# Other steps for the set-up and output products inside a pipelined attention loop

### What does this kernel compute?

```
x: (2, 1024, 128) float32, 16 heads of 8
Q = (x @ W_k.T) split into heads
squared_dist = |Q_s|^2 - 2 Q_s.Q_t + |Q_t|^2
attn = softmax(-squared_dist / sqrt(8))
context_q = attn @ Q
attn_out = (context_q @ merged(W_k, W_v)) / sqrt(8)
return attn_out @ W_o.T
```

### What was edited?

The projections for the next unit are issued in steps 5 and 10 of a unit instead of 4 and 9, the norm products in steps 7 and 12 instead of 5 and 10. The heads product stays in step 2. Batch 0's two output products move from steps 0 and 12 of unit 4 to step 1 of unit 4 and step 1 of unit 5. On VectorE the addition of the second goes with it to unit 5, and the division for batch 0's second half moves from between the two halves of the sides to the end of unit 4. The number and size of all instructions stay as they are.

```diff
-        HEADS_AT, PROJ_AT, NORM_AT = 2, (4, 9), (5, 10)
+        HEADS_AT, PROJ_AT, NORM_AT = 2, (5, 10), (7, 12)
...
-                    if u == GROUPS and i in (0, 12):
-                        out1_pe(pe, 0, i // 12, 7)
+                    if GROUPS <= u <= GROUPS + 1 and i == 1:
+                        out1_pe(pe, 0, u - GROUPS, 7)
...
-                if u == GROUPS:
-                    out1_dve(dve, 0, 0, 7, 1)
+                if GROUPS <= u <= GROUPS + 1:
+                    out1_dve(dve, 0, u - GROUPS, 7, 1)
                 if u < NB1 - 1:
                     prep1_dve(dve, u + 1)
                     values1_dve(dve, u + 1)
                     sides1_dve(dve, u + 1, 0, 7)
-                if u == GROUPS:
-                    norm1_dve(dve, 0, 1)
                 store1_dve(dve, u, 0)
                 if u < NB1 - 1:
                     sides1_dve(dve, u + 1, 1, 7)
                 if u == GROUPS:
-                    out1_dve(dve, 0, 1, 7, 1)
+                    norm1_dve(dve, 0, 1)
```

### Where does the old version spend its time?

The page is one execution under the profiler, slowest core; times in us unless marked ns, Lnnn a source line. Parts: engine busy times, 40 slices in busy tenths (PEclk is TensorE's granted clock), DMA queues, the critical chain, the costliest instruction groups (busy, mean ns, idle before and its releaser), DMA issues.

```text
span 1097.4 us, 18772 instructions
## 1 busy us (share of the span) xinstructions
PE 1004.7 (92%) x6927; PEld 596.8 (54%) x6927; DVE 700.0 (64%) x1454; ACT 707.4 (64%) x1031; POOL 556.2 (51%) x482
## 2 busy tenths in 40 slices
PE   4789999999999999999467999999998399999997
PEld 3456666666666666665353222233222277888786
DVE  6777777777777767773463223353122589999998
ACT  3356656666666656665224999999998376666564
POOL 2267877777787778778100000000000157887885
PEclk9899999999999999999768999999999689999999
DMA  2000000000000001100000000000000003121211
GB/s 94 8 9 9 8 9 1 9 8 9 8 9 8 8 8 19 40 1 1 1 1 3 9 12 13 10 9 13 13 8 9 4 1 118 58 94 60 77 39 39
DMA packets 24927, 23.52 MB, mean 21 GB/s; under 512 B 17612, under 2 KB 20316, under 8 KB 23820
## 3 DMA queue, kind: packets, MB, share of 16 engines
q1 hardware_dynamic: 24844, 22.42, 7.2%
HBM read 19.20 MB, written 1.11 MB: 19 GB/s over the span
## 4 chain that ended last, share of the span: by engine, by line
PE 66%; DVE 18%; issue 9%; ACT 3%; SPq 1%; POOL 1%; DMA 1%; DVEq 0%; ACTq 0%; POOLq 0%
PE banks L470 11%; PE banks L1054 10%; PE banks L1042 7%; DVE big L1359 5%; PE banks L338 5%; PE banks L395 4%; PE banks L444 4%; PE banks L478 3%; PE banks L489 3%; PE banks L450 3%; PE banks L448 3%; PE banks L446 3%; PE banks L421 2%; ACT prob L570 2%; PE banks L994 2%
## 5 line engine op out<-in xcount | busy, mean ns | idle before, releaser
L773 POOL TENSOR_TENSOR pacc<-pacc,prob 128x1024 f32<-128x1024 f32 (+3 forms) x160 | 274.7, 1717 | 58.4 <-ACT prob L570 46.8
L1063 ACT ACTIVATE prob<-banks 128x1024 f32<-128x1024 f32 x256 | 238.7, 1099 | 21.4 <-PE banks L1042 21.4
L570 ACT ACTIVATE prob<-banks 128x1024 f32<-128x1024 f32 (+1 forms) x160 | 150.4, 941 | 132.3 <-PE banks L450 128.0
L1392 POOL TENSOR_TENSOR big<-prob,big 128x512 fp32r<-128x512 f32 x108 | 165.1, 1548 | 59.7 <-ACT big L1342 33.0
L470 PE MATMUL banks<-prob,v 128*64 128x512 f32 (+3 forms) x768 | 142.7, 493 | 0.6 <-DVE zz L697 0.3
L1348 ACT ACTIVATE prob<-banks,w 128x512 f32<-128x512 f32 x144 | 94.4, 685 | 71.5 <-PE banks L1310 71.3
L1008 POOL TENSOR_TENSOR wqkv<-wqkv 64x512 f32<-64x512 f32 x8 | 8.3, 1032 | 258.0 <-DVE wqkv L1004 258.0
L1054 PE MATMUL banks<-prob,v 128*32 128x512 f32 x1024 | 137.1, 608 | 0.8 <-DVE pacc L1071 0.3
L1042 PE MATMUL banks<-big 32*128 32x512 f32 x512 | 108.9, 512 | 6.7 <-DVE big L1029 5.8
L1330 PE MATMUL banks<-big 128*128 128x512 f32 x432 | 106.7, 393 | 4.4 <-POOL big L1392 4.4
L1042 PEld LDWEIGHTS banks<-big 32*128 32x128 f32 x512 | 46.1, 185 | 116.5 <-ACT prob L1063 81.0
(11 more groups left out here) (221 smaller groups left out, 1704.5 us busy)
## 6 DMA issues: line engine op xcount, KB each, us to landing
prob<-gate_rows SPq DMA_DIRECT2D x8, 1024.0 KB, 4.7
w<-in_experts SPq DMA_DIRECT2D x9, 514.0 KB, 3.6
wqkv<-in_wqkv SPq DMA_DIRECT2D x16, 193.0 KB, 2.4
x<-in_x SPq DMA_DIRECT2D x4, 256.0 KB, 4.0
zz<-pacc SPq DMA_DIRECT2D x64, 16.0 KB
wpr<-pacc SPq DMA_DIRECT2D x64, 16.0 KB
out<-x SPq DMA_DIRECT2D x4, 256.0 KB, 2.3
wpr<-in_wpr SPq DMA_DIRECT2D x1, 512.0 KB, 6.0
```

The lines of the kernel that those rows point to most:

```text
L570: act.activation(pr[:, g % NRING, :, 0:wd], banks[:, 2 * (j % 2):2 * (j % 2) + 2, 0:wd], ACT.Exp, scale=SCALE0).then_inc(s_exp, 1)
L773: pool.tensor_tensor(pacc[:, half, :, o:BLK], pacc[:, half, :, o:BLK], p_[:, :, at:at + wd], ALU.add).then_inc(s_padd, 1)
L1063: act.activation(prob[:, n % NP1, :], banks[:, 2 * (n % 3):2 * (n % 3) + 2, :].rearrange("p b c -> p (b c)"), ACT.Exp, scale=2 * SCALE1).t ...
L1392: pool.tensor_tensor(act2[1][:, tb % 2, i, :], hid[:, tb % 2, i, :], act2[0][:, tb % 2, i, :], ALU.subtract).then_inc(s_hlP, 1)
```

### What were the times without the change?

| | |
|---|---|
| median of 3 runs | 1101.64 us (1101.56 to 1103.21) |
| profiled execution: its own time | 1099.16 us |
| profiled execution: span | 1097.4 us |
| TensorE busy | 1004.7 us (92%) |
| VectorE busy | 700.0 us (64%) |
| ScalarE busy | 707.4 us (64%) |
| mean granted TensorE clock | 0.961 |
| TensorE / ScalarE busy in 655 to 687 us of the span | 31.93 / 30.41 us |

### Did it help?

The edit hardly moved the run time (-0.25%).

The changed kernel takes 1100.05 us (median of 20 runs, 1097.45 to 1103.08), the kernel before in the same measurements 1102.16 us (20 runs, 1098.83 to 1108.18). The medians differ by 2.11 us. The ratio with its interval is formed from the single runs and not from the two medians: it is 0.9975, with a 95% interval of 0.9964 to 0.9986, which is about 2.8 us faster, somewhere between 1.5 and 4.0 us.

What follows compares the result with a forecast made beforehand. ScalarE's exponentials were taken as the limit, with TensorE keeping only a small lead. Set-up products gain 3.1 us and output products 0.3 us, together 3.4 us, so 1101.64 becomes about 1098.3 us, range 1096.2 to 1100.8.

Steps and rivals of the forecast that it cites:

- a gain of 3.4 us: Whole kernel: 3.1 us from the set-up products plus 0.3 us net from batch 0's output products; chance of faster 0.72.
- A norm product with a free step ahead of it costs 0.24 us instead of 0.46 us: Each norm product, twice a unit in seven units: finds one step's gain of TensorE, saving 0.22 us each time.
- The projection still meets the full lead and still costs about 0.44 us: Both projections of each unit, moved to steps 5 and 10: cost in ScalarE idle time unchanged at about 0.44 us.
- the predicted 3.1 us: Set-up products: 0.22 us saved twice a unit, in seven units, all of it on the path.
- About a microsecond of room in each place: VectorE's sides before the step 10 projection and the next unit's first scores: about a microsecond spare, so delay unlikely.
- the strongest way to end slower: VectorE's late sides hold step 10's projection or next scores, 0.7 us in each of seven units: 1103.5 us; held unlikely.
- In steps 1 of units 4 and 5 both inputs should be ready, which returns 0.70 us: Batch 0's two output products: their waits for VectorE, 0.31 and 0.39 us, should vanish, returning 0.70 us.
- Each then stands directly before the heads product ...: about 0.2 us lost each: Batch 0's output products in step 1: no time to recover before the heads product, about 0.2 us lost each.
- the 0.3 us: Batch 0's two output products: net gain, 0.70 us of waits returned less about 0.2 us lost each.

### Why was the prediction right in direction and too large in the loop?

**The main cause.** The kernel became faster (ratio 0.9975, interval 0.9964 to 0.9986) because a free step now lies between each projection and its norm product. ScalarE's exponentials pace this loop at 0.915 us each, and TensorE needs 1.61 us for a step that takes ScalarE 1.83 us. So TensorE gains 0.22 us a step, up to the small lead over ScalarE that the three pairs of score banks allow, and an added product uses this lead up. Back to back, the projection and the norm product each left ScalarE short, by 0.44 and 0.46 us; with one free step between them the norm product costs 0.24 us. Put back next to each other in the changed kernel (steps 5, 6, 10, 11), they make the loop 254.17 us, against 251.92 us as changed and 253.76 us before, and the whole time falls back to that of the kernel before (ratio 1.0011, interval 0.9992 to 1.0030). Taken one after another in this order, the parts of the change are: batch 0's output products moved alone, 253.76 to 252.91 us; then all four set-up products one step later without a free step, 254.17 us, a loss of 1.26 us; then the free steps, 251.92 us, a gain of 2.25 us. The free steps are thus the largest part, and the moved output products (0.85 us) the other.

**What was predicted.** 1098.3 us, range 1096.2 to 1100.8, from a gain of 3.4 us; measured 1100.05 us, inside the range. By the medians the gain is 2.1 us, by the ratio about 2.8 us with an interval of 1.5 to 4.0. The loop itself gained 1.84 us in the trace, which lies inside that interval but is little more than half of what was forecast for it; whether anything else was gained is not shown, as the rest of the program is unchanged and varies more than that from run to run.

**A norm product with a free step ahead of it costs 0.24 us instead of 0.46 us: right.** The merged rows of exponentials give 0.23 to 0.24 us for each, in all seven units. Whether a second free step would take away the rest was not run.

**"The projection still meets the full lead and still costs about 0.44 us": right for the first, wrong for the second.** At step 5 it cost 0.44 us, at step 10 it cost 0.66 us. This took back one of the two gains of each unit: 0.22 us, seven times, 1.5 of the predicted 3.1 us. The product with the values in step 10 is the first of the unit's second half and reuses the bank that VectorE's copy of the context sums has just to empty. It starts 0.15 us after the copy's end, which is 1.06 us behind its scores instead of the 0.83 us of an ordinary step, and a projection right behind it finds TensorE's lead already spent. At step 9 the projection had stood ahead of this product, so that the copy ended while the projection ran (675.28 + 0.69 = 675.97, with the next scores at 676.20 in the kernel before) and cost nothing. Of the 0.23 us, 0.14 us are the copy itself (with the first norm product at step 6, so that VectorE was free, the distance was 0.97 us and the unit 31.13 us instead of 31.23), and 0.09 us come from VectorE, whose sides, begun by the norm product of step 7, ran until 676.96 and stood ahead of the copy in its order. With the set-up products in steps 4, 6, 9 and 11 both parts were gone: the second projection cost 0.44 us again, a unit took 31.00 us, the loop 249.79 us. The Trainium skill, PSUM — Partial Sum Buffer, section "Engine vs sequencer instructions", says that VectorE's queue is strictly first in, first out; the trace agrees, the copy started at 676.88 us as the last of the sides ended, 0.23 us after the scores, where a free VectorE began it 0.13 us after them.

**"About a microsecond of room in each place" for VectorE: right for the waits it looked at, but one was overlooked.** This was said of the strongest way to end slower, in which VectorE's sides hold TensorE's next product; its sum is off, as seven times 0.7 us less the gains of 3.4 us make 1103.1 us and not 1103.5 us. Neither the projection at step 10 nor the next unit's scores waited for the sides. The copy of the context sums, in VectorE's order between the two halves of the sides, was a third place, and it was late by the 0.09 us above.

**"In steps 1 of units 4 and 5 both inputs should be ready, which returns 0.70 us": half wrong.** The inputs are those of batch 0's two output products. The second product waited for nothing (0.39 us before). The first waited 0.55 us, against 0.31 us before. The queue of transfers issues the next weight loads only when the second projection is done, and the packing of the context stands behind these loads in its order; with the projection a step later, loads and packing were later too (the loads at 711.09 us, while the copy that the packing needed had ended at 708.79), and the division began 11.79 us behind the copy instead of 9.82 us. With the packing issued ahead of the loads the first output product waited for nothing and the loop took 251.31 us, 0.61 us less; with the output products moved but the set-up products in their old steps it did not wait either, and the loop took 252.91 us. The Trainium skill, DMA: Bandwidth & Descriptors, section "Anatomy of one DMA — SWDGE (gpsimd) path", describes the path from GpSimd and notes that a semaphore wait happens on the issuing sequencer before dispatch, not in the DMA engines. The trace agrees for SyncE's queue here: nothing of the packing was issued while the queue waited for TensorE's projection.

**"Each then stands directly before the heads product ...: about 0.2 us lost each": wrong, and the 0.3 us came out by luck.** Measured as what it adds to its unit, an output product cost 1.07 us (the first) and 0.89 us (the second) before. With the output products moved and the set-up products left in their old steps neither waited, and each cost 32.02 - 31.47 = 0.55 us: the loop gained 253.76 - 252.91 = 0.85 us, more than the 0.70 us of the two waits, so the forecast loss of 0.4 us in all does not show. In the changed kernel the second again cost 0.55 us (759.72 - 727.94 = 31.78 us for its unit, against 31.23), but the first 1.15 us (727.94 - 695.56 = 32.38 us), because of its new wait of 0.55 us. Together they gained 1.96 - 1.70 = 0.26 us: a loss that did not occur and a wait that was not foreseen cancelled.

**The sum as it is.** Two norm products gain 0.44 us a unit, less 0.22 us for the second projection, times seven: 1.54 us. The output products gain about 0.3 us. Together that is the 1.84 us of the loop.

### What carries over to other kernels?

When a second engine paces a loop and TensorE only keeps a small lead, extra products did best here one at a time, each after at least one free step, and just ahead of, not behind, a step that is held for another reason. Before a product is moved, list everything that hangs on its end in every engine's order, the transfer queue's too: here one step later on TensorE moved a copy on VectorE, weight loads on the queue and the packing behind them. When single runs spread over more than the gain, a distance between two fixed instructions in the trace settles what whole times can't.

### What did the runs show that was not expected?

A wait too short to appear in the list of waits still cost time. With the first projection and norm product one step earlier (steps 4 and 6, the second pair at 10 and 12), no wait of TensorE on VectorE's copy is listed any more, and yet the product behind the copy started 0.14 us later than in an ordinary step, and a unit took 31.13 us, 0.13 us more than with the second projection at step 9 (31.00 us).

The loop was far steadier than the program. Three of five expected loops came out to about a tenth of a microsecond (252.9, 251.3 and 249.9 us, measured 252.91, 251.31 and 249.79 us). The other two, reckoned without the 0.14 us of a prompt copy, were too short by 0.7 and 0.9 us (253.5 and 250.4 us, measured 254.17 and 251.29 us). The whole time of the changed kernel meanwhile varied from 1097.45 to 1103.08 us.
